# Quantised cross attention: values moved ahead of the stack fill in TensorE's order, repeats moved from VectorE to GpSimd

**Profile.** One profiled execution on the slowest core, in us unless ns is written; L12 is line 12 of the kernel. 1 busy time (PEld: TensorE's weight loads), 2 busy tenths in 40 slices (PEclk: granted clock), 3 DMA queues, 4 the chain that ended last, 5 costly groups with the idle time before them and its releaser, 6 DMA issues.

```text
span 2349.9 us, 21748 instructions
## 1 busy us (share of the span) xinstructions
PE 1977.2 (84%) x7536; PEld 997.8 (42%) x7536; DVE 1310.7 (56%) x2574; ACT 919.0 (39%) x1681; POOL 389.7 (17%) x248
## 2 busy tenths in 40 slices
PE   8999989956666666666688998799998999979998
PEld 3466544333333333333344443333333333325885
DVE  1477564966666666666756537345454255532555
ACT  0277401155545554554522113144341344433552
POOL 1000010054444444444321001000000000003000
PEclk9999989968787877787899999799999999998999
DMA  7133200100000000000002010111210011400000
GB/s 256 41 80 70 99 0 0 48 25 1 1 0 1 1 0 1 0 1 1 0 1 100 0 59 5 40 31 41 72 35 21 10 33 39 142 22 21 1 1 36
DMA packets 23996, 78.39 MB, mean 33 GB/s; under 512 B 7504, under 2 KB 7632, under 8 KB 21072
## 3 DMA queue, kind: packets, MB, share of 16 engines
q1 hardware_dynamic: 23888, 77.01, 11.0%
HBM read 43.43 MB, written 2.10 MB: 19 GB/s over the span
## 4 chain that ended last, share of the span: by engine, by line
PE 65%; DVE 21%; ACT 9%; issue 3%; DMA 1%; SPq 1%; POOL 0%; POOLq 0%; DVEq 0%; ACTq 0%
PE psum L483 30%; PE psum L774 10%; DVE qa_mx L1025 7%; ACT qa_r L1393 6%; PE psum L645 4%; PE psum L766 4%; PE psum L632 4%; PE psum L540 3%; PE psum L748 3%; PE psum L599 2%; DVE qa_m L1032 2%; PE psum L520 2%; PE psum L529 1%; ACT qa_ka L1386 1%; DVE qa_rzrep L1052 1%
## 5 line engine op out<-in xcount | busy, mean ns | idle before, releaser
L1393 ACT ACTIVATE qa_r<-psum,qa_nb,qa_sq 128x1024 uint8<-128x1024 f32 x256 | 307.0, 1202 | 339.9 <-DVE qa_nb L1034 339.9
L1025 DVE TENSOR_REDUCE qa_mx<-psum 128x1 f32<-128x1024 f32 x256 | 312.0, 1219 | 122.5 <-PE psum L632 122.0
L1600 POOL CAST qa_rt<-qa_words 128x2048 bf16<-128x2048 uint8 x128 | 242.4, 1894 | 400.6 <-DVE qa_words L1042 294.3
L1195 DVE TENSOR_REDUCE ca_mx<-psum 128x1 f32<-128x512 f32 x256 | 173.1, 690 | 199.6 <-PE psum L748 199.6
L774 PE MATMUL psum<-ca_e,ca_v 128*64 128x512 f32 x512 | 260.8, 611 | 0.0
L599 PE MATMUL psum<-ident,qa_r 128*128 128x128 f32 x512 | 110.4, 355 | 174.9 <-ACT qa_ka L1386 113.1
L632 PE MATMUL psum<-qa_ka,qa_qa 96*128 96x512 bf16 x512 | 180.7, 460 | 83.1 <-ACT qa_r L1393 76.0
L1519 ACT ACTIVATE ca_e<-psum 128x512 f32<-128x512 f32 x256 | 149.4, 597 | 229.3 <-PE psum L766 227.9
L599 PEld LDWEIGHTS psum<-ident,qa_r 128*128 128x128 f32 x512 | 83.1, 185 | 224.9 <-ACT qa_ka L1386 128.7
L645 PE MATMUL psum<-qa_rt,qa_v 128*32 128x256 bf16 x1024 | 178.1, 334 | 0.0
L1042 DVE TENSOR_SCALAR qa_words<-psum 128x512 uint32<-128x512 uint32 x128 | 87.7, 685 | 109.8 <-PE psum L599 109.8
(11 more groups left out here) (246 smaller groups left out, 3143.1 us busy)
## 6 DMA issues: line engine op xcount, KB each, us to landing
ca_ks<-ca_kp SPq DMA_DIRECT2D x96, 128.0 KB, 2.3
ca_qs<-ca_qp SPq DMA_DIRECT2D x96, 64.0 KB, 2.0
sa_qs<-sa_high SPq DMA_DIRECT2D x32, 128.0 KB, 2.3
sa_ks<-sa_high SPq DMA_DIRECT2D x32, 128.0 KB, 2.3
qa_ctx<-in_ctx SPq DMA_DIRECT2D x1, 4096.0 KB, 13.2
ca_ctx<-in_ctx SPq DMA_DIRECT2D x2, 2048.0 KB, 10.4
me_w<-in_me_w SPq DMA_DIRECT2D x2, 2048.0 KB, 9.2
x_feat<-in_x_feat SPq DMA_DIRECT2D x2, 1024.0 KB, 8.5
```

The lines of the kernel that those rows point to most:

```text
L1025: v.tensor_reduce(qa_mx[:, h % 2, t, c:c + 1], qa_pair(u), AX_X, ALU.max).then_inc(qa_max, 1)
L1195: v.tensor_reduce(ca_mx[:, i // 2, i % 2:i % 2 + 1], bank(n % 2), AX_X, ALU.max).then_inc(ca_max, 1)
L1393: s.activation(qa_r[:, n % 3, c * 1024:(c + 1) * 1024], qa_pair(u), ACT.Exp, bias=qa_nb[:, h % 2, t:t + 1], scale=qa_sq[:, t, h:h + 1], ac ...
L1600: g.tensor_copy(qa_rt[:, p % 3, :, n % 2 * P:(n % 2 + 1) * P].rearrange("p (b j) q -> p b j q", b=4), qa_words[:, n % 3, :].bitcast(U8).re ...
```

**Starting point.**

| what | number |
|---|---|
| median time, 3 runs | 2351.18 us (2350.97 to 2356.08) |
| the profiled execution | 2351.71 us, span 2349.9 us |
| busy: PE, DVE, ACT, POOL | 84%, 56%, 39%, 17% of the span |
| 700 to 800 us, in the changed stage: PE, DVE, ACT, POOL busy | 66.8, 66.0, 50.2, 44.8 us of 100 |
| granted TensorE clock, 700 to 800 us | 0.80 of full speed |
| ScalarE's exponent (L1393), 256 of them | 1202 ns each |
| VectorE's maximum of a half (L1025), 256 | 1219 ns each |
| VectorE's product of maximum and scale (L1032) | 331 ns mean, 0.22 and 0.41 us in single rows |
| GpSimd's spreading of words (L1600), 128 | 1894 ns each |

**Computes.**

```python
q = (x @ Wq + bq).reshape(1, B * N, H, hd)            # 1024 rows, 16 heads of 32
kv = (cond @ Wkv + bkv).reshape(1, -1, 2, H, hd)      # 2048 keys
k, v = (kv[:, :, 0], kv[:, :, 1])
scale = 1.0 / np.sqrt(hd)
q, k, v = (transpose(t, (0, 2, 1, 3)) for t in (q * scale, k, v))
q = _fq_sym(q, axis=-1)              # round to -127..127 times a scale per row
k = _fq_sym(k, axis=-1)
v = _fq_sym(v, axis=2)
attn = softmax(einsum('bhqd,bhkd->bhqk', q, k), axis=-1)
attn = _fq_unsigned(attn, axis=-1)   # round to 0..255 times (row maximum / 255)
out = einsum('bhqk,bhkd->bhqd', attn, v)
return out @ Wp + bp
```

**Change tried.** Within a tile TensorE now runs second scores, values, stack fill, next first scores, transposed words. The repeats of the queries (three copies) and of the inverse row sums (32 copies) are made by GpSimd in place of VectorE, with a semaphore of their own for the second. The maximum of the two halves is now a reduce, and the scale and the constant go into one instruction after it.

```diff
@@ TensorE, what turns the inverse row sums
-                    pe.wait_ge(qa_rz_made, 4 * (i + 1))
+                    pe.wait_ge(qa_rzrep_made, 4 * (i + 1))
@@ TensorE, the loop over tiles
                 if n < QT:
                     qa_scores(2 * n + 1)
+                if LAG <= n < QT + LAG:
+                    qa_values((n - LAG) // 2, (n - LAG) % 2)
                 if n <= QT and qa_extra(n):
                     qa_turn(qa_extra(n))
                 if n + 1 < QT:
                     qa_scores(2 * n + 2)
                 if 1 <= n <= QT:
                     qa_turn(("r", n - 1))
-                if LAG <= n < QT + LAG:
-                    qa_values((n - LAG) // 2, (n - LAG) % 2)
@@ VectorE, qa_bias
-                step(v.scalar_tensor_tensor(qa_m[:, h % 2, t:t + 1], mx[:, 0:1], mx[:, 1:2], qa_nsq[:, t, h:h + 1],
-                                            ALU.max, ALU.mult))
-                v.tensor_scalar(qa_nb[:, h % 2, t:t + 1], qa_m[:, h % 2, t:t + 1], LN255, None, ALU.add
-                                ).then_inc(qa_nb_made, 1)
+                step(v.tensor_reduce(qa_m[:, h % 2, t:t + 1], mx, AX_X, ALU.max))
+                v.tensor_scalar(qa_nb[:, h % 2, t:t + 1], qa_m[:, h % 2, t:t + 1], qa_nsq[:, t, h:h + 1], LN255,
+                                ALU.mult, ALU.add).then_inc(qa_nb_made, 1)
@@ VectorE, qa_inverse (qa_repeat_q and its calls are gone from VectorE)
-                if h >= 4 and h % 4 == 0:
-                    dve.wait_ge(qa_turned, qa_no["z1", h // 4 - 1])
                 step(v.tensor_reduce(qa_z[:, h % 2, :], qa_zp[:, h % 2, :, :], AX_X, ALU.add))
-                step(v.reciprocal(qa_rz[:, :], qa_z[:, h % 2, :]))
-                v.tensor_copy(qa_rzrep[:, :, h % 4, :], qa_rz[:, :].unsqueeze(2).broadcast_to([P, TT, HD])
-                              ).then_inc(qa_rz_made, 1)
+                if h >= 1:
+                    dve.wait_ge(qa_rzrep_made, h)
+                v.reciprocal(qa_rz[:, :], qa_z[:, h % 2, :]).then_inc(qa_rz_made, 1)
@@ GpSimd
+            def repeat_q(h):
+
+                if h >= 1:
+                    pool.wait_ge(qa_turned, qa_no["qa", h - 1])
+                g.tensor_copy(qa_qrep[:, :, :, :], qa_qint[:, :, h * HD:(h + 1) * HD].unsqueeze(2)
+                              .broadcast_to([P, TT, 3, HD])).then_inc(qa_qrep_made, 1)
+
+            def repeat_rz(h):
+
+                pool.wait_ge(qa_rz_made, h + 1)
+                if h >= 4 and h % 4 == 0:
+                    pool.wait_ge(qa_turned, qa_no["z1", h // 4 - 1])
+                g.tensor_copy(qa_rzrep[:, :, h % 4, :], qa_rz[:, :].unsqueeze(2).broadcast_to([P, TT, HD])
+                              ).then_inc(qa_rzrep_made, 1)
+
+            repeat_q(0)
             for h in range(2):
                 for i in range(5):
                     split_k(h, i)
+            repeat_q(1)
             for n in range(QT):
                 h, t = divmod(n, TT)
                 spread_words(n)
+                if t == 3 and h > 0:
+                    repeat_rz(h - 1)
+                if t == 5 and h + 2 < HEADS:
+                    repeat_q(h + 2)
                 if t < 5 and h + 2 < HEADS:
                     split_k(h + 2, t)
+            repeat_rz(HEADS - 1)
```

More of the change, by code:

```diff
@@ L220, in decoder_program @@
         qa_turned, qa_taken = sem("qa_turned"), sem("qa_taken")
-        qa_qrep_made = sem("qa_qrep_made")
+        qa_qrep_made, qa_rzrep_made = sem("qa_qrep_made"), sem("qa_rzrep_made")
         qa_rt_made, qa_pv, qa_oz, qa_rz_made = sem("qa_rt_made"), sem("qa_pv"), sem("qa_oz"), sem("qa_rz_made")
@@ L1047, in qa_inverse @@
                 dve.wait_ge(qa_exp, 2 * TT * (h + 1))
-                if h >= 4 and h % 4 == 0:
-                    dve.wait_ge(qa_turned, qa_no["z1", h // 4 - 1])
                 step(v.tensor_reduce(qa_z[:, h % 2, :], qa_zp[:, h % 2, :, :], AX_X, ALU.add))
-                step(v.reciprocal(qa_rz[:, :], qa_z[:, h % 2, :]))
-                v.tensor_copy(qa_rzrep[:, :, h % 4, :], qa_rz[:, :].unsqueeze(2).broadcast_to([P, TT, HD])
-                              ).then_inc(qa_rz_made, 1)
-            def qa_repeat_q(h):
                 if h >= 1:
-                    dve.wait_ge(qa_turned, qa_no["qa", h - 1])
-                v.tensor_copy(qa_qrep[:, :, :, :], qa_qint[:, :, h * HD:(h + 1) * HD].unsqueeze(2)
-                              .broadcast_to([P, TT, 3, HD])).then_inc(qa_qrep_made, 1)
+                    dve.wait_ge(qa_rzrep_made, h)
+                v.reciprocal(qa_rz[:, :], qa_z[:, h % 2, :]).then_inc(qa_rz_made, 1)
             def qa_take_z(g, c):
@@ L1067, in qa_take_z @@
                                        bank(6), ALU.mult, ALU.mult).then_inc(qa_taken, 1)
-            dve.wait_ge(qa_ints, 1)
-            qa_repeat_q(0)
             dve.wait_ge(qa_vt, KT)
-            qa_repeat_q(1)
             qa_maximum(0)
@@ L1085, in _ @@
                     qa_inverse(n // TT - 1)
-                if n % TT == 4 and n // TT + 2 < HEADS:
-                    qa_repeat_q(n // TT + 2)
             qa_inverse(HEADS - 1)
```

**Predicted.** The changed stage was taken as bound by a loop through three engines. Savings of 160 us (clock up) and about 95 us (clock falling) were weighed, leaning to the first: 2351 less 143 is 2208 us, 2178 to 2256 in 8 cases of 10.

**Effect.** New time over old: 0.942, so faster.

The changed kernel takes 2217.60 us (median of 4 runs, 2210.52 to 2221.73) where the kernel before took 2353.38 us on the same chip. The ratio is 0.942, with a 95% interval of 0.9392 to 0.9447: 135.8 us less. The profiled execution took 2217.79 us, with a span of 2216.0 us.

What follows compares the result with a forecast made beforehand.

Steps and rivals of the forecast that it cites:

- the prediction's main step: In stack tiles, values run while TensorE would idle: 1.82 us less, some 0.9 us more if the clock stays up; about 5.2 us.
- 160 us (clock up): Whole-stage saving if TensorE's clock stays up: 45 stack tiles at 2.7 us, 15 inverse at 1.5, 68 others at 0.23.
- 95 us (clock falling): Whole-stage saving if TensorE's clock still falls: 45 stack tiles at 1.9 less 0.6 us, plus 22 and 14 us.
- 2.7 us each: Saving forecast in each of 45 stack tiles, from 7.89 to about 5.2 us, if the clock stays up.
- the inverse tiles: Without VectorE's 1.82 us repeat ahead of a maximum, 15 tiles fall from 5.48 to about 3.95 us, 1.5 us each.
- 56 ordinary tiles at 0.23 us each: The forecast gave 68 tiles that are neither stack nor inverse tiles 0.23 us each.
- the bias: On VectorE, the new form of maximum, scale and constant is some 0.2 us shorter in every tile.
- GpSimd had the time: GpSimd, 45% busy, takes on about 1.5 us a head from the moved repeats and has time for it.

**Why the prediction was right, and where a step missed.**

The prediction was 2208 us with 2178 to 2256 us as its range; 2217.6 us was measured.

**The main cause.** The kernel is faster because TensorE's values product no longer stands between ScalarE's copy of a stack (a block of queries or keys turned for the next head; three tiles of a head fill one) and the next scores. Before, in a typical stack tile, TensorE idled 2.98 us for that copy, and then needed 2.87 us, 1.82 us of them for the values, before the second scores of the next tile, which VectorE waited for, even started; afterwards it needs 0.49 us. The 42 stack tiles of heads 1 to 14 fell from 7.74 to 5.28 us, 103 of the 135.8 us. With the order put back alone the kernel took 2301.9 us, 84 us more than the 2217.6 us of the changed one, and its stack tiles took 7.43 us. The order works in two ways. It takes the values off the path, and the clock is still up behind the gap: the transposes there ran at full speed in all 42 stack tiles, before in 4. In a tile of the kernel before whose gap was filled with repeated transposes, at full clock, the 2.87 us were 1.56 us; by that estimate the clock is about 1.3 us of the 2.4 us saved and the place of the values about 1.1 us. This was the prediction's main step, with 1.82 us for the values and 0.9 us for the rest at full clock, 5.2 us for a stack tile, and it held.

**That the total came so near is partly luck.** The prediction weighed a sum of 160 us (clock up) against one of 95 us (clock falling) and settled on 143; 135.8 us were measured, and neither case came about. Against the terms of the 160: the 42 stack tiles brought 103.2 us where 2.7 us each make 113, largely because they had taken 7.74 us in the mean and not the 7.89 us of the row read; the inverse tiles (in which VectorE had repeated the inverse row sums) brought 18.8 us where 22 were forecast; 56 ordinary tiles at 0.23 us each make 13 us and brought nothing. Six tiles in which TensorE turns the repeated inverse sums brought 9.7 us, for which the sum had no term of its own; with the order put back they took 40.9 us and not 32.8.

**The order pays more with the new bias, which the prediction missed.** It gave the bias "some 0.2 us" in every tile. The undisturbed tile did fall by 0.19 us (3.88 to 3.69), but with the old bias put back into the changed kernel it took 2264.3 us, 46.7 us more. The 0.2 us agree with the durations of single instructions if 0.41 us in the trace before is taken for the product's own time. It was a wait already: VectorE's product of maximum and scale takes 0.22 us alone, and where GpSimd's spreading of words into bf16 runs, it ends when that ends. The new order lays the spreading over the product, whose mean went from 332 to 574 ns in the kernel before with the new order alone; that kernel took 2294.1 us, only 58 us less than before, where the prediction's terms for the order without the bias gave about 110 us (45 tiles at 2.7 less 0.2 us). There the transposes behind the gap were also slow in 20 of 42 stack tiles. The new bias and the repeats were not put into the kernel before one at a time, so how the difference between the 58 us and the 84 us divides among them is read from the traces and not shown by a run. The Trainium skill's "SBUF — State Buffer", "Who interferes with whom", names this kind of instruction, with two inputs in SBUF, as one that GpSimd's reads block; the trace agrees, 0.22 us free against 0.60 and 0.80 us under a spreading.

**The clock was taken as one of two cases; it was neither.** The prediction either kept the clock up everywhere (160 us) or let it fall in the stack tile and behind it (95 us). In the changed kernel, with gaps of 0.7 to 3.0 us, the transposes behind the gap ran at full speed in all 42 stack tiles, so that these gained their 0.9 us, and in many the clock fell about 1 us later: in 27 of the 42 the values then took more than 1.5 us, mostly 1.89 us, and since they now stand ahead of the next first scores, the tiles behind a stack took 4.14 and 4.11 us where undisturbed ones took 3.69. Filling the gap with repeated stack fills, which changes nothing else, took 15.7 us off (2201.9 us, clock 0.97 against 0.90). By itself the clock gave less than the order: the kernel before with its gap filled gained 27 us. That understates it, as the filling also moved the product of VectorE under other GpSimd instructions, 0.82 us in the mean at the end of a stack tile against 0.23, some 25 us in all (estimate).

**The repeats were sized right in their tile, short in what follows.** The prediction expected 1.5 us in each of 15 inverse tiles, 22 us. With the repeats back on VectorE these tiles cost 23.4 us more, but the kernel 34 us more: VectorE's hold lengthens TensorE's next gap, from 2.50 to 4.07 us in the mean, and the clock is low behind it. The 1.82 us that this repeat took on VectorE look like a wait as well: each of the 16 ended 0.15 us after the end of a spreading. In the changed kernel the inverse tile took 4.21 us and not 3.95, again by the low clock; with the gap filled it took 3.69. GpSimd had the time, as predicted: its two repeats take 0.40 and 0.83 us a head, and TensorE waited for its spreading for 0.9 us in all.

**Left open.** Why the clock falls behind some gaps of 2 us and not behind others was not tried. The length of the gap alone does not decide it: a gap of 2.98 us had slow transposes behind it in most such tiles of the kernel before, and full-speed ones in the changed kernel. Nor was the gap filled with the old order and the new bias, which would part the clock from the place of the values by a run, nor the new order in stack tiles only.

**What to carry to other kernels.**

In a loop across engines that stalls on one copy, put the work that nobody waits for ahead of the stall and leave behind it only what the next engine needs. Check what that work now stands ahead of: here it delayed the first scores of the tile after wherever the clock was low. Before a reordering, look at the short operations of VectorE that run beside GpSimd: if a single form has two durations and the longer ones end with GpSimd's instruction, it is a wait, which can move and grow when the order changes. Replace such a form first, here by a reduce and a product with a per-partition scalar: the reordering brought 58 us without that and without the moved repeats, and 84 us on top of both.

**What the runs showed of the hardware.**

- A product of 128x1 elements on VectorE took 0.22 us alone and 0.40 to 0.90 us beside GpSimd's cast of 128x2048 bytes, ending within 0.02 us of it in 107 of 128 tiles of the kernel before with the new order alone; beside GpSimd's TENSOR_TENSOR of 128x512 elements it waited in the same way, 0.92 us in one tile with the gap filled. A reduce of 128x2 took 155 ns and the product with a scalar per partition 214 ns, without such a wait beside the same instructions.
- The repeat of 128x256 elements took 1.82 us on VectorE beside the spreading, ending 0.15 us after it, and 0.40 us on GpSimd.
- TensorE's clock can fall after the gap is over: behind a gap of 1.99 us the transposes took 0.66 us, as at full clock, and the values 1.2 us after their start took 1.89 us, as at 1.2 GHz, with a granted clock of 0.50 over 836 to 838 us. Repeated transposes whose result is the same kept the clock at 0.97 over 600 to 1000 us, where it was 0.90, and made the kernel 15.7 us faster.
